# Graph attention: adjacency rows packed in pairs before the transpose, and transposed one tile late

**Profiler page.** How to read it: one execution, slowest core, us unless ns; L and a number is a source line. 1 busy time by engine, 2 the same in 40 slices (tenths; PEclk the granted TensorE clock), 3 DMA queues, 4 the chain that set the end, 5 groups by cost and what they waited for, 6 DMA issues and landing times.

```text
span 2755.0 us, 94788 instructions
## 1 busy us (share of the span) xinstructions
PE 2640.7 (96%) x37132; PEld 2263.7 (82%) x37132; DVE 2421.9 (88%) x4504; ACT 2113.9 (77%) x2030; POOL 133.0 (5%) x149
## 2 busy tenths in 40 slices
PE   7999997999999999999999999999999999899998
PEld 3555554999999999999999999999999999844443
DVE  6787778999999999899999999999999999756666
ACT  5666666798989989898998989999998999612222
POOL 1422001200000000000000000000000000000000
PEclk9999998999999999999999999999999999999999
DMA  8776664111211111121111111111112111255554
GB/s 227 187 193 174 157 151 109 28 33 34 44 32 37 35 40 36 32 44 31 37 36 39 36 32 44 32 36 43 32 36 40 36 31 35 82 144 158 147 152 129
DMA packets 319616, 205.28 MB, mean 75 GB/s; under 512 B 280848, under 2 KB 281360, under 8 KB 315280
## 3 DMA queue, kind: packets, MB, share of 16 engines
q1 hardware_dynamic: 298512, 127.21, 19.4%
q0 software_dynamic: 7040, 41.95, 7.6%
q10 hardware_dynamic: 13824, 33.56, 3.1%
HBM read 164.13 MB, written 55.31 MB: 80 GB/s over the span
## 4 chain that ended last, share of the span: by engine, by line
PE 63%; issue 20%; DVE 11%; ACT 2%; DMA 1%; SPq 1%; DVEq 1%; POOL 0%; ACTq 0%; POOLq 0%
PE ps L973 54%; PE ps L907 2%; PE ps L909 2%; PE ps L908 2%; DVE state L690 2%; ACT state L485 2%; DVE state L703 2%; DVE neg L718 1%; DVE prod L588 1%; DMA a_row<-in_L_gnn_a 1%; DVE xT_lo L572 1%; PE ps L920 1%; SPq L311 0%; DVE row L591 0%; DVE s L591 0%
## 5 line engine op out<-in xcount | busy, mean ns | idle before, releaser
L485 ACT ACTIVATE state<-s1row,s 128x1024 int8<-128x1024 f32 x1536 | 1614.9, 1137 | 69.1 <-PE ps L973 42.5
L973 PE MATMUL ps<-rhs,state 128*128 128x130 f16 x16384 | 1228.0, 220 | 48.7 <-DVE neg L718 48.7
L973 PE MATMUL ps<-rhs,neg 128*128 128x130 f16 x16384 | 1229.0, 220 | 4.4 <-DVE neg L718 4.1
L973 PEld LDWEIGHTS ps<-rhs,state 128*128 128x128 fp8e4 x16384 | 1009.5, 98 | 51.6 <-issue 51.4
L973 PEld LDWEIGHTS ps<-rhs,neg 128*128 128x128 fp8e4 x16384 | 1009.6, 98 | 6.6 <-issue 6.2
L703 DVE SCALAR_TENSOR_TENSOR state<-state,adjT 128x512 uint32<-128x512 uint32 x1024 | 705.0, 689 | 35.4 <-ACT state L485 25.5
L718 DVE TENSOR_SCALAR neg<-state 128x1024 uint16<-128x1024 uint16 x1024 | 427.4, 423 | 0.0
L690 DVE TENSOR_SCALAR state<-s1row,s 128x1024 uint8<-128x1024 f32 x512 | 384.0, 750 | 44.4 <-issue 44.4
L510 ACT ACTIVATE ev<-ps 128x1040 f32<-128x1040 f32 x128 | 132.8, 1038 | 118.0 <-PE ps L973 118.0
L907 PE MATMUL ps<-w_hi,xT_hi 128*128 128x512 f16 x512 | 195.1, 381 | 17.2 <-DVE xT_lo L572 15.2
L907 PE MATMUL ps<-o_w,hT_hi 128*128 128x512 f16 x512 | 195.0, 381 | 11.7 <-DMA hT_lo<-hid_d 11.7
(11 more groups left out here) (91 smaller groups left out, 1723.3 us busy)
## 6 DMA issues: line engine op xcount, KB each, us to landing
adj_in<-in_adj POOLq DMA_DIRECT2D x32, 1024.0 KB, 9.6
s1row<-s_d SPq DMA_DIRECT2D x63, 512.0 KB, 4.2
xin<-in_x SPq DMA_DIRECT2D x32, 512.0 KB, 9.6
seq_d<-seq_o ACTq DMA_DIRECT2D x64, 256.0 KB, 4.5
hid_d<-vbuf SPq DMA_DIRECT2D x128, 128.0 KB, 2.4
xres<-in_x SPq DMA_DIRECT2D x32, 512.0 KB, 5.1
out<-ybuf ACTq DMA_DIRECT2D x32, 512.0 KB, 5.2
stage<-seq_d SPq DMA_DIRECT2D x60, 256.0 KB, 2.9
```

Source lines behind the costliest of these rows:

```text
L485: nc.scalar.activation(state[:, slot, jj, :].bitcast(I8), s1row[:, slot_row, :], ACT.Sign, scale=-1.0, bias=ns2[:, head, j:j + 1]).then_in ...
L973: return nc.tensor.matmul(ps[:, k, br * V2:(br + 1) * V2], m[:, sl, jj, k * P:(k + 1) * P].bitcast(F8), rhs[:, par, j, br, :], start=start ...
```

**Starting point.**

| what | us |
|---|---|
| median time | 2758.37 |
| the profiled execution's time | 2756.75 |
| its span in the profile | 2755.0 |
| PE busy in the span | 2640.7 |
| DVE busy | 2421.9 |
| ACT busy | 2113.9 |
| PE busy from 150 to 300 us | 143.49 |
| DVE busy from 150 to 300 us | 119.37 |
| ACT busy from 150 to 300 us | 95.43 |

**Reference program.**

```python
# x (4096, 1024), adj (4096, 4096) of 0 and 1, H = 16 heads of 64
seq = (x @ W_seq).reshape(N, H, DH)
score1 = jnp.einsum('nhd,d->hn', seq, a1)
score2 = jnp.einsum('nhd,d->hn', seq, a2)
scores = score1[:, :, None] + score2[:, None, :]
scores = jax.nn.leaky_relu(scores, negative_slope=0.2)
scores = scores + (1.0 - adj)[None, :, :] * MASK_VAL
attn = jax.nn.softmax(scores, axis=-1)
hidden = jnp.einsum('hij,jhd->ihd', attn, seq).reshape(N, D_IN)
hidden = hidden @ W_out + b_out
out = layernorm(x + elu(hidden))
```

**Patch.** Two neighbouring rows of adj, 2p and 2p+1, now lie on one partition: the even row is loaded into `adj_in`, the odd one into the single buffer `adj_odd`. ScalarE's degree pass writes each as bytes into one half of a 16-bit word, in place in `adj_in`. VectorE turns the word into fp16 with a factor and a floor. One fp16 transpose then moves two rows, and the PSUM value is copied as a 16-bit integer, which is two bytes of `adjT`; ScalarE makes all these copies. A pair of rows' blocks is transposed in the odd tile of its pair and the following even one. The loops of this stage are unrolled on PE, ACT and DVE.

```diff
-    adj_t = adj.rearrange("(t p) c -> t p c", p=P)
+    adj_t = adj.rearrange("(t p e) c -> t e p c", p=P, e=2)
...
             def load_adj(r):
...
+                pool.wait_ge(s.degree_made, 2 * r + 2)
+                pool.dma_start(adj_odd[:, :], adj_t[r + 1, 1, :, :]).then_inc(s.odd_loaded, DMA)
+                if r > 0:
+                    pool.wait_ge(s.adjT_written, 4 * r)
+                    pool.dma_start(adj_in[:, (r + 1) % 2, :], adj_t[r + 1, 0, :, :])\
+                        .then_inc(adj_loaded[(r + 1) % 2], DMA)
...
+            def packed(r):
+                return adj_in[:, r % 2, :].bitcast(U8).rearrange("p (j e) -> p j e", e=2)
...
+                nc.scalar.activation(packed(r)[:, :, e], rows, ACT.Copy,
+                                     accum_out=degree[:, r % 2, e:e + 1]).then_inc(s.degree_made, 1)
...
+            def adj_copy(r, g):
+                act.wait_ge(s.adjT_written, 4 * r + g + 1)
+                nc.scalar.activation(adjT[:, 8 * g:8 * g + 8, 2 * r * P:2 * (r + 1) * P].bitcast(U16),
+                                     adjT_ps[g % 2], ACT.Copy).then_inc(s.adjT_act, 1)
...
+            def project_tile(t):
+                r, u = t // 2, t % 2
+                first, back = (2, r - 1) if u == 0 else (0, r)
+                following = (r, 1) if u == 0 else (r + 1, 0)
+                if back >= 0:
+                    adj_copy(back, first)
+                if t > 0 and following[0] < NT // 2:
+                    degrees(*following)
                 seq_copy(t, u, 0)
+                if back >= 0:
+                    adj_copy(back, first + 1)
+                if t + 1 < NT:
                     x_high(t + 1, 1 - u)
+                if t == 0:
+                    degrees(*following)
                 seq_copy(t, u, 1)
...
+            def fix_adj(r):
+                dve.wait_ge(s.degree_made, 2 * r + 2)
+                nc.vector.tensor_scalar(lonely[:, :], degree[:, r % 2, :], 0.0, MASK_ONE, ALU.is_equal, ALU.mult)\
+                    .then_inc(s.lonely_made, 1)
...
+                nc.vector.tensor_scalar(adj_in[:, r % 2, :].bitcast(F16), adj_in[:, r % 2, :].bitcast(U16),
+                                        MASK_ONE, floor[:, 0:1], ALU.mult, ALU.add).then_inc(s.adj_fixed, 1)
...
+            def project_tile(t):
+                if t % 2 == 0 and t > 0:
+                    fix_adj(t // 2)
                 scores(t, 0)
+                if t + 1 < NT:
+                    x_low(t + 1, (t + 1) % 2)
...
+                for n in range(2):
+                    if t > 1:
+                        pe.wait_ge(s.seq_copied, 2 * (t - 2) + n + 1)
+                    project(2 * u + n, xT_hi[:, u, :], xT_lo[:, u, :], w_hi, w_lo, n, arriving=(t + n == 0))\
+                        .then_inc(s.proj_written, 1)
+                    if n == 0:
+                        if back >= 0:
+                            transpose_adj(back, first + 1)
+                        if t + 1 < NT:
+                            transpose_x(t + 1, (t + 1) // 2, 1 - u)
```

More of the change, by code:

```diff
@@ L107, in build @@
         ph1 = ExitStack()
-        ident_b = sb("ident_b", [P, P], BF16, ph1)
+        ident_h = sb("ident_h", [P, P], F16, ph1)
         w_hi = sb("w_hi", [P, KT, D], F16, ph1)
@@ L116, in build @@
         adj_in = sb("adj_in", [P, 2, N], BF16, ph1)
+        adj_odd = sb("adj_odd", [P, N], BF16, ph1)
         a_row = sb("a_row", [P, 2, DH], F32, ph1)
         smax = sb("smax", [P, H, NT], F32, ph1)
-        degree = sb("degree", [P, 2], F32, ph1)
-        lonely = sb("lonely", [P, 1], F32, ph1)
+        degree = sb("degree", [P, 2, 2], F32, ph1)
+        lonely = sb("lonely", [P, 2], F32, ph1)
+        floor = sb("floor", [P, 1], F32, ph1)
         ph1.close()
@@ L183, in build @@
         xT_ps = ps[:, 0:2, :].rearrange("p a c -> p (a c)")
-        adjT_ps = [ps[:, 2 + b, :].bitcast(BF16).rearrange("p (g c) -> p g c", c=P) for b in range(2)]
+        adjT_ps = [ps[:, 2 + b, :].bitcast(F16).rearrange("p (g c) -> p g c", c=P) for b in range(2)]
         proj_ps = [ps[:, 4 + b, :] for b in range(4)]
         names = """ident_made a_loaded w_hi_made w_split
-            degree_made lonely_made adj_fixed xT_written xhi_made xlo_made adjT_written adjT_act
-            adjT_dve proj_written seq_copied seq_reduced prod_made score_made
+            degree_made lonely_made floor_made adj_fixed xT_written xhi_made xlo_made adjT_written adjT_act
+            odd_loaded proj_written seq_copied seq_reduced prod_made score_made
             stat_made stat_reduced ginv_made expin_made exp_made s1T_written s1T_copied
@@ L331, in _ @@
         def _(pool):
-            pool.dma_start(adj_in[:, 0, :], adj_t[0, :, :]).then_inc(adj_loaded[0], DMA)
-            for i, m in enumerate((ident_b, ident_f)):
+            pool.dma_start(adj_in[:, 0, :], adj_t[0, 0, :, :]).then_inc(adj_loaded[0], DMA)
+            for i, m in enumerate((ident_h, ident_f)):
                 nc.gpsimd.memset(m[:, :], 0.0).then_inc(s.ident_made, 1)
@@ L338, in _, with load_adj @@
                     .then_inc(s.ident_made, 1)
[L340 to L344, removed]
+            def load_adj(r):
+                pool.wait_ge(s.degree_made, 2 * r + 2)
[4 more added lines that the diff above has]
+                        .then_inc(adj_loaded[(r + 1) % 2], DMA)
             pool.wait_ge(w_loaded[0], DMA)
-            pool.dma_start(adj_in[:, 1, :], adj_t[1, :, :]).then_inc(adj_loaded[1], DMA)
+            pool.dma_start(adj_odd[:, :], adj_t[0, 1, :, :]).then_inc(s.odd_loaded, DMA)
+            pool.wait_ge(w_loaded[KT - 1], DMA)
+            pool.dma_start(adj_in[:, 1, :], adj_t[1, 0, :, :]).then_inc(adj_loaded[1], DMA)
             for k in range(KT):
@@ L351, in _ @@
                     .then_inc(s.wo_read, DMA)
-                load_adj(k + 1, k + 2)
+                load_adj(k)
                 pool.wait_ge(s.wo_read, (k + 1) * DMA)
@@ L366, in _ @@
                         .then_inc(s.wo_stored, DMA)
-            load_adj(KT + 1, NT // 2)
+            for r in range(KT, NT // 2 - 1):
+                load_adj(r)
             pool.wait_ge(s.stat_made, 2)
@@ L417, in _, with degrees @@
         def _(act):
[L419 to L422, removed]
+            def packed(r):
+                return adj_in[:, r % 2, :].bitcast(U8).rearrange("p (j e) -> p j e", e=2)
+            def degrees(r, e):
+                if e == 0:
+                    act.wait_ge(adj_loaded[r % 2], (r // 2 + 1) * DMA)
+                    rows = adj_in[:, r % 2, :]
+                else:
+                    act.wait_ge(s.odd_loaded, (r + 1) * DMA)
+                    rows = adj_odd[:, :]
+                nc.scalar.activation(packed(r)[:, :, e], rows, ACT.Copy,
+                                     accum_out=degree[:, r % 2, e:e + 1]).then_inc(s.degree_made, 1)
             def x_high(t, u):
@@ L442, in seq_copy @@
                               seq_o[:, n * HALF:(n + 1) * HALF]).then_inc(seq_stored[n], DMA)
[L444 to L447, removed]
+            def project_tile(t):
[6 more added lines that the diff above has]
+                    degrees(*following)
                 seq_copy(t, u, 0)
-                adj_copy(t, 2)
-                if more:
+                if back >= 0:
+                    adj_copy(back, first + 1)
+                if t + 1 < NT:
                     x_high(t + 1, 1 - u)
-                adj_copy(t, 3)
-                if first:
-                    degrees(t + 1, r + u, 1 - u)
+                if t == 0:
+                    degrees(*following)
                 seq_copy(t, u, 1)
@@ L459, in _ @@
                 if k == 1:
-                    degrees(0, 0, 0)
+                    degrees(0, 0)
                 act.wait_ge(w_loaded[k], DMA)
@@ L463, in _ @@
                     .then_inc(s.w_hi_made, 1)
[L464 to L470, removed]
+            for t in range(NT):
+                project_tile(t)
+            for g in range(2, 4):
+                adj_copy(NT // 2 - 1, g)
             act.wait_ge(s.s1T_written, 1)
@@ L559, in _ @@
                 nc.vector.sem_inc(seq_stored[n], DMA)
-            def fix_adj(t, u):
-                dve.wait_ge(s.degree_made, t + 1)
-                nc.vector.tensor_scalar(lonely[:, :], degree[:, u:u + 1], 0.0, None, ALU.is_equal)\
+            def fix_adj(r):
+                dve.wait_ge(s.degree_made, 2 * r + 2)
+                nc.vector.tensor_scalar(lonely[:, :], degree[:, r % 2, :], 0.0, MASK_ONE, ALU.is_equal, ALU.mult)\
                     .then_inc(s.lonely_made, 1)
-                dve.wait_ge(s.lonely_made, t + 1)
-                nc.vector.tensor_scalar(adj_in[:, u, :], adj_in[:, u, :], lonely[:, 0:1], MASK_ONE,
-                                        ALU.max, ALU.mult).then_inc(s.adj_fixed, 1)
+                dve.wait_ge(s.lonely_made, r + 1)
+                nc.vector.scalar_tensor_tensor(out=floor[:, :], in0=lonely[:, 1:2], scalar=256.0,
```

(44 more changed lines are left out.)

**Outcome.** New time over old: 1.0045, so close to no change.

The changed kernel takes 2769.0 us (median of 8 runs, 2762.25 to 2774.71) against 2757.13 us before (8 runs, 2751.39 to 2760.15). The ratio is 1.0045, 95% interval 1.0031 to 1.006: slower by 12 us.

The account below looks back on a forecast made before the run. The prediction took the late even-row load and the serial chain behind it to bound the projection stage: 14 pairs lose 15 us, 7 us return, 8 to 12 us more expected, giving 2768 us, range 2732 to 2795.

Parts of the forecast that it names:

- main step: Projection stage: late-requested even rows, then a serial chain, set each pair at 28.4 us, against 27.6 before.
- The removed work: Projection stage: 32 of 64 transposes go, so TensorE's floor falls from 26.2 to 24.4 us a pair.
- The landing: Even tile: even rows requested 5.8 us in, behind the odd rows at about 2.8, land about 18.6 us in.
- The serial part after it: From landed even rows: degree pass 3.8 us, sequence copy 0.6, five VectorE operations 3.9, low half 1.2, hand-overs; 9.8 in all.
- The sum: Projection stage: 14 pairs lose 1.1 us on average, 15 us; 7 us come back; 8 to 12 us more expected.
- the start and the two pairs without a load: Projection stage: its start and the two pairs without such an even-row load return 7 us.
- The other side: Projection stage: even rows land by 15 us, a pair takes 25 us, kernel about 2726 us; faster was given 0.32.

**Why the prediction was right, and where it was not.**

The forecast was 2768 us, slower; the measured median is 2769.0 us. Its main step, that the late load of the even rows sets the pair, was right. Several sizes were off and partly cancel.

**The main cause.** The kernel got slower because the even rows of adj, which ScalarE awaits once per pair of tiles, are requested late and behind the odd rows. Packing halves the adjacency transposes, but the even rows of the next pair can only be requested when the previous pair's buffer has been transposed, in the middle of an even tile, and the odd rows' load, not needed for most of a pair, stands ahead of them in the same queue. The even rows then take 12.1 us to land in the median, where a single load took 9.7 us before. ScalarE waits for the even rows in its fixed order, ahead of everything that the next tile's projection needs. With the even rows requested first, and nothing else changed, the kernel took 2718.0 us, 51 us less than changed and 1.5% faster than before. With ScalarE's degree pass over them merely moved behind the high part of x it took 2724.3 us. Each of the two removes the whole loss.

**The removed work.** The forecast had TensorE's own need fall from 26.2 to 24.4 us a pair, with nothing of it gained as long as the load binds. TensorE's busy time did fall by 25 us and VectorE's by 60 us while the kernel got slower. With the even rows first a pair took 25.1 us, so the floor of 24.4 us was nearly reached.

**The landing.** The even rows were to land 18.6 us into the even tile's projection. In the pair whose even tile begins at 194.80 us they did at 213.73, 18.9 us in. The terms inside: the odd rows requested at 3.4 us and not 2.8, the even rows at 6.1 and not 5.8, a landing of 12.8 us as forecast. The serial part after it was forecast at 9.8 us and took 9.0 (213.73 to 222.73): the five VectorE operations took 3.6 us and not 3.9, the other steps together 0.5 us less. A pair was forecast at 28.4 us: that one took 27.9, the mean of 13 is 28.1.

**The sum.** Forecast were 14 pairs at 1.1 us lost, 15 us, and 7 us returned by the start and the two pairs without a load. Both terms were too large. The pairs lost 28.11 - 27.46 = 0.65 us, 8.5 us over 13 pairs; the forecast had taken 26.8 us for the later pairs of before, and from 262.86 to 426.80 us they took 27.3 us. The start returned nothing. The first pair that needs both loads was not singled out: its requests stood 1.5 us apart, the load took 16.2 us, and the pair 34.4 us (37.75 to 72.18), 6 us more than the others. Behind it the changed kernel was 2.3 us late (72.18 us against 69.86 for the pass that opens the third pair), 13 pairs later 10.9 us (437.67 against 426.80), and at the last sequence copy 8.3 us, so the end gave back 2.6 us. For the kernel 8 to 12 us had been forecast. That 15 - 7 and 8.5 - 0.2 give nearly the same is luck. It is partly luck too that the median was met: the trace after, of the shortest run, is only 5.5 us longer than the one before, the median is 12 us longer, and the granted clock goes down from 0.986 to 0.980 with the time of the runs, for which the forecast had no term.

**What was not foreseen.** Behind TensorE's idle time in each pair (15 waits of 1.2 to 6.6 us) its clock was at times at 1.2 GHz, for 3.4 us behind the wait that ended at 222.73 us, which costs 1.7 us. With 12 idle-filling matmuls per pair the kernel took 2760.6 us instead of 2769.0: 8.4 us of the 12 us lost, although more was computed. With the late load but without most of the slow stretches the kernel is then some 3 us slower than before, which its interval (0.9996 to 1.0024) doesn't tell from no difference; the slow stretches make up the rest. Both have one root, since with the even rows requested first the waits shrank from 41.8 to 8.8 us (75 to 430 us) and no slow stretch was left from 60 to 420 us.

**Unrolling.** The forecast gave it no part, and this was wrong as a general statement. Unrolling the same loops of the kernel before, and nothing else, made it 21 us slower, most of it in the untouched attention stage (1942.4 us instead of 1917.7 in the traces). In the changed kernel it costs nothing like that: its attention stage took 1913.9 us, and with the loops rolled up the kernel took 2782.4 us, 8 to 13 us more. Why the attention stage depends on what stands ahead of it stays open; in the trace TensorE's pauses without a visible releaser grew from 57.6 to 76.8 us there.

**The other side.** The way to a faster kernel was named as even rows that land by 15 us into the even tile, a pair of 25 us and 2726 us. That is nearly what the changed order of requests gave: the even rows took 9.5 us and landed 15.7 us into the tile (202.4 to 218.1), a pair took 25.1 us, the kernel 2718.0 us.

**What to carry to other kernels.**

When a change shares or merges buffers, write down for each load when its buffer comes free, what stands ahead of it in its queue, and what its waiter blocks in its own program order: here the engines had 25 to 60 us less to do and the kernel lost 12 us. Request first what is needed first. Some waits of 2 to 7 us on TensorE cost more than themselves here, so look at the granted clock just behind them; and time unrolling by itself, since it moved a stage that it didn't touch.

**What the runs showed of the hardware.**

- Of two 1 MB adjacency loads requested within 1.1 us of each other, the first (the even rows) landed after 9.5 us and the second 6.3 us later. With the odd rows requested 1.5 us ahead, these landed after 10.2 us and the even rows 5.8 us later.
- After 3.5 us without a matmul, TensorE's granted clock fell to its lower level for 3.4 us, 0.9 us after it had started again (matmuls every 0.43 us instead of 0.215). Not every such gap did it, and not the longest ones alone: waits of 6.6, 2.1, 3.5, 2.0 and 4.6 us had a slow stretch around or behind them, waits of 3.3 and 3.4 us had none.
- Twelve matmuls of 2.75 us in all, put into the gap, left one slow stretch instead of five and made the kernel 8.4 us faster.
- The same attention code took 1909.5 to 1942.4 us in seven kernels that differ only ahead of it (one trace each). The longest, behind unrolled loops, had 50 pauses of TensorE without a visible releaser where the kernel before had 29.
